# A graph-attention and mixture-of-experts kernel: the fine half of a split weight one step later, and the second norm's shift ahead of the row sum

### What does this kernel compute?

```python
def gnn(inp, adj, W1, W2, W3):
    h1, h2, h3 = inp @ W1, inp @ W2, inp @ W3
    e = leaky_relu(einsum('bnd,bmd->bnm', h1, h2), 0.2)
    e = where(adj[None] > 0, e, -1e12)
    return relu(softmax(e) @ h3)

def ffn(x, router_w, w1, w2, w3):
    probs = softmax(flat @ router_w.T)
    topk_probs, topk_idx = top_k(probs, 2)      # normalised to sum 1
    h = silu(flat @ w1[e].T) * (flat @ w3[e].T)
    return sum over the two experts e of gate[e] * (h @ w2[e].T)

x = x + gnn(layernorm(x), adj, W1, W2, W3)
x = x + ffn(layernorm(x), router_w, w1, w2, w3)
```

### What does the change do?

VectorE makes the fine half of expert e in step e + 3 instead of e + 2, while ScalarE still makes the coarse half in step e + 2; SyncE's store and reload move with the fine half. And `second_shift`, 14 or 15 short VectorE instructions, is called directly behind the `residual` that makes the statistics, ahead of the row sum and its reciprocal and of the first norm's statistics.

```diff
@@ SyncE
             for i in range(NB + 2):
-                e = i - SPLIT_FROM
+                e = i - SPLIT_FROM - 1
                 if 0 <= e < E:
                     sp.wait_ge(w_lo_set, e + 1)
@@ VectorE
                 if 0 <= i - 2 < NB:
                     residual(i - 2)
+                    if i - 2 == GROUPS[GROUP_OF[i - 2]][-1]:
+                        second_shift(GROUP_OF[i - 2])
                 if 0 <= b < NB:
                     dve.wait_ge(probs_set, b + 1)
                     wait(dve, att_set, b)
@@
-                if 0 <= i - 2 < NB and i - 2 == GROUPS[GROUP_OF[i - 2]][-1]:
-                    second_shift(GROUP_OF[i - 2])
                 for r in ROUTE_OF[i]:
                     route_on(r)
                 for k, step in NORM_STEP.items():
                     if step + 1 == i:
                         first_shift(k)
-                e = i - SPLIT_FROM
+                e = i - SPLIT_FROM - 1
                 if 0 <= e < E:
                     dve.wait_ge(w_hi_set, e + 1)
```

### Where does the old version spend its time?

One profiled execution on the slowest core, in us unless ns is written; L12 is line 12 of the kernel. 1 busy time (PEld: TensorE's weight loads), 2 busy tenths in 40 slices (PEclk: granted clock), 3 DMA queues, 4 the chain that ended last, 5 costly groups with the idle time before them and its releaser, 6 DMA issues.

```text
span 662.0 us, 8200 instructions
## 1 busy us (share of the span) xinstructions
PE 460.1 (70%) x2123; PEld 349.7 (53%) x2123; DVE 416.7 (63%) x1243; ACT 314.4 (47%) x653; POOL 390.5 (59%) x315
## 2 busy tenths in 40 slices
PE   4566657575768642103988899999989998997930
PEld 3455546363556531102666576766666676775720
DVE  4857755857778768710766576767767666773730
ACT  3455457465765723001544455555545554553520
POOL 4310540172765747771077787878778787687855
PEclk9766667666777755555999999999999999998975
DMA  8503536342221212236367787968879797787623
GB/s 213 153 18 108 194 102 190 112 173 103 81 72 58 69 41 64 101 135 244 121 171 194 197 200 196 214 177 203 197 210 207 192 202 193 185 185 204 107 25 27
DMA packets 59598, 96.62 MB, mean 146 GB/s; under 512 B 7072, under 2 KB 44320, under 8 KB 53536
## 3 DMA queue, kind: packets, MB, share of 16 engines
q1 hardware_dynamic: 32992, 77.34, 35.4%
q0 software_dynamic: 26560, 18.76, 19.5%
HBM read 61.75 MB, written 34.33 MB: 145 GB/s over the span
## 4 chain that ended last, share of the span: by engine, by line
POOL 31%; issue 18%; DMA 14%; DVE 14%; PE 11%; ACT 11%; SPq 1%; POOLq 0%; ACTq 0%; DVEq 0%
POOL out_dram L829 23%; DMA out_dram<-y_row,xt 12%; POOL sorted_rows L804 7%; ACT xn L416 3%; ACT rows L403 3%; PE ps L270 2%; DVE stats L535 2%; PE ps L271 1%; PE ps L272 1%; PE ps L311 1%; ACT w L472 1%; DVE low L650 1%; ACT att L458 1%; ACT rows L409 1%; PE ps L314 1%
## 5 line engine op out<-in xcount | busy, mean ns | idle before, releaser
L829 POOL DMA_INDIRECT out_dram<-y_row,xt x156 | 248.9, 1595 | 108.2 <-issue 45.2
L804 POOL DMA_INDIRECT sorted_rows<-rows,where x128 | 126.0, 985 | 134.5 <-DVEq L629 97.6
L496 ACT ACTIVATE act<-ps 128x512 f32<-128x512 f32 (+1 forms) x117 | 69.8, 596 | 156.3 <-PE ps L272 156.3
L742 DVE TENSOR_TENSOR hid<-ps,act 128x512 f32<-128x512 f32 (+1 forms) x117 | 80.7, 690 | 99.9 <-PE ps L272 99.6
L270 PE MATMUL ps<-x_hi,w 128*128 128x512 f32 (+1 forms) x234 | 99.7, 426 | 1.8 <-DMA w<-split_w 1.8
L272 PE MATMUL ps<-x_hi,w 128*128 128x512 f32 (+1 forms) x234 | 93.1, 398 | 0.0
L271 PE MATMUL ps<-x_lo,w 128*128 128x512 f32 (+1 forms) x234 | 92.8, 396 | 0.0
L724 DVE TENSOR_TENSOR hid_lo<-hid,hid_hi 128x512 fp32r<-128x512 f32 (+1 forms) x117 | 80.3, 687 | 9.3 <-ACT hid_hi L483 9.3
L483 ACT ACTIVATE hid_hi<-hid 128x512 fp32r<-128x512 f32 (+1 forms) x117 | 72.7, 623 | 0.0
L270 PE MATMUL ps<-hid_hi,w 128*128 128x512 f32 (+1 forms) x117 | 49.6, 424 | 21.4 <-ACT y_sb L488 21.4
L346 PE MATMUL ps<-ident,xt 128*128 128x128 f32 x156 | 24.8, 283 | 45.2 <-DMA xt<-sorted_rows 45.2
(11 more groups left out here) (142 smaller groups left out, 795.3 us busy)
## 6 DMA issues: line engine op xcount, KB each, us to landing
w<-split_w SPq DMA_DIRECT2D x39, 1066.0 KB, 6.0
xt<-sorted_rows SPq DMA_DIRECT2D x39, 260.0 KB, 2.9
split_w<-w SPq DMA_DIRECT2D x8, 1066.0 KB, 5.0
w_raw<-weights_dram SPq DMA_DIRECT2D x8, 533.0 KB, 6.1
x_in<-x_dram SPq DMA_DIRECT2D x16, 256.0 KB, 5.4
out_dram<-x_in SPq DMA_DIRECT2D x16, 256.0 KB, 4.4
out_dram<-y_row,xt POOLq DMA_INDIRECT x156, 4.7
sorted_rows<-fill SPq DMA_DIRECT2D x9, 260.0 KB, 2.8
```

Source lines behind the costliest of these rows:

```text
L496: SCA.activation(act[j % 2][0:m, :], h1_ps[j % 2][0:m, :], ACT.Silu).then_inc(act_set, 1)
L742: DVE.tensor_tensor(hid[j % 3][0:m, :], h3_ps[j % 2][0:m, :], act[j % 2][0:m, :], ALU.mult).then_inc(hid_set, 1)
L804: POOL.indirect_dma_start(out=sorted_rows, out_offset=bass.IndirectOffsetOnAxis(ap=where[k][r % SR][:, c:c + 1], axis=0), in_=rows[k][:, b ...
L829: POOL.indirect_dma_start(out=out, out_offset=bass.IndirectOffsetOnAxis(ap=xt[i % XR][:, g, C:C + 1].bitcast(i32), axis=0), in_=y_row[i % ...
```

### What were the times without the change?

| | |
|---|---|
| time, median of 3 runs | 663.21 us (661.94 to 664.76) |
| profiled execution | 663.8 us, span 662.0 us |
| mean granted TensorE clock | 0.822 |
| busy in the span | PE 460.1, DVE 416.7, POOL 390.5, ACT 314.4 us |
| coarse copy of a weight (L472, ACT) | 8 times, median 1087 ns, first starts at 45.9 us, last at 157.0 us |
| fine half (L680, DVE) | 8 times, median 1270 ns, 47.0 to 158.1 us |
| scatter of 128 rows (L804, POOL) | 128 times, 985 ns each |
| reload of a weight | 6.1 us from issue to landing |

### What was predicted before the run?

The loop of steps, not an engine's total, sets the time until the last norm. Seven split steps give 24 us, the step behind 2 more, less 3 to 4 for the first steps: about 22.5 gained, 640.5 us, range 634 to 649.

### Did it help?

Run time went down by 4.3%.

The changed kernel took 635.01 us (median of 4 runs, 634.13 to 636.19) against 663.48 us before: ratio 0.957, 95% interval 0.955 to 0.960. 28.5 us are gone, where 22.5 were forecast.

What follows compares the result with a forecast made beforehand.

Steps and rivals of the forecast that it cites:

- The main cause: In steps that split a weight, VectorE's wait for ScalarE's coarse half, 24.5 us in five steps, would go wholly.
- ScalarE's waits, for the scores and for the second norm's shift: ScalarE waits in turn: 17.9 us for the scores and, in steps with a second norm, 11.2 us for the shift.
- Two steps with a split would take 24.8 us instead of 31.76: Two steps that split a weight would take nearly the 24.44 us of two without one, say 24.8.
- VectorE would not keep up, with only 15 us gained: VectorE, busy some 22.7 us of two split steps, may not follow once nearly full; some 15 us gained.
- Seven steps of 15.9 us at 12.4, and the step behind them 2 more: Steps with coarse copies at 45.9 to 157.0 us give 24 us; the step behind the last split 2 more.
- the first steps' other work: First norms and two single-block groups in the first steps take 3 to 4 us off the gain.
- The term that was too small: Second norm's shift comes 0.87 us sooner, with row sum and reciprocal now behind it; nothing else named as passed.
- The second norm's shift would pay 0.87 us where ScalarE waits for it: In steps with a second norm, the shift comes 0.87 us sooner, as row sum and reciprocal stand behind it.
- The gain would arrive whole at the end: Every microsecond the steps lose before the third group from the end, scattered at 239.26 us, moves all that follows.
- The way to a slower kernel: Subtraction delays placing and next scores by 1.27 us in eight steps, weight reload a step late: 665 us; slower 0.02.

### Why was the prediction right, and where it fell short?

The prediction said faster, 640.5 us with a range of 634 to 649; measured were 635.01 us against 663.48.

**The main cause: VectorE stood still for a copy that ScalarE makes at the end of its step, and ScalarE then stood still for what VectorE owed it.** As forecast. In the kernel before, VectorE waited 24.5 us in five steps (90 to 170 us) for the coarse half, and ScalarE 17.9 us for the scores in the same stretch. With the fine half one step late and nothing else changed, the kernel took 639.1 us against 663.9 in the same runs: 24.75 of some 28.5 us. When only a wait for the fresh coarse half was put back into the full change, unused, the kernel took 646.6 us: that wait alone cost 11.6 us. With the subtraction too back in its old step, only the shift staying early, it took 656.2 us, 9.6 us more. That is near eight times the 1.27 us of the subtraction (10.2), so what the copy's result needed on VectorE counted too, though the single steps differ by -0.2 to 2.2 us and not evenly by 1.27.

The prediction named ScalarE's waits, for the scores and for the second norm's shift, but not all that lies between the copy and them. The chain of work in the trace of the kernel before, 109 to 141 us, shows two forms of it. In the step with a second norm it runs from the copy over the subtraction and the scores to the residual, the statistics and the shift, for which ScalarE waits (3.73 us before 119.83), and through its two norms to the next copy. In the step without one it runs from the copy over the subtraction, the placing of the routed rows (127.2 to 129.2 us) and the scores to the exponentials, TensorE's products (3.9 us) and ScalarE's attention and norm.

The reason is visible in the order of rows, TensorE's product that the next scores need and then VectorE's:

```profile
133.44 1.92 PE L327 MATMUL ps<-xnT,qT 128*128 128x128 f32 x8
...
141.16 1.27 DVE L680 TENSOR_TENSOR w<-w_raw,w 128x1066 fp32r<-128x1066 f32 x1 [7.25 <-ACT w L472]
142.46 0.86 DVE L650 TENSOR_TENSOR low<-ps,cap 64x256 f32<-64x256 f32 x2
```

VectorE idled 7.25 us ahead of the subtraction at 141.16 us while the scores of the next block, whose input was there from 135.4 us on, stood behind it. By the Trainium skill's page "PSUM — Partial Sum Buffer", section "Engine vs sequencer instructions", the queues of ScalarE, VectorE and GpSimd are strictly first in, first out. The traces agree: in the kernel with the unused wait the scores stand behind 4.29 us of idle time.

```profile
86.87 0.86 DVE L650 TENSOR_TENSOR low<-ps,cap 64x256 f32<-64x256 f32 x2 [4.29 <-ACT w L472]
```

A part of the gain may have come through TensorE's clock, which the prediction did not name. In the two steps with a split the granted clock was 0.66 of full speed before and 0.79 after, and the same 94 products were busy 21.07 us and then 17.83. TensorE's work on the chain was 3.9 us before and 6.9 us after; an estimate from these times and that ratio is 0.6 to 1.3 of the 7.1 us that the two steps gained. No run held the clock apart from the waiting, so this share stays open.

**Two steps with a split would take 24.8 us instead of 31.76.** Right: 24.66 us. That VectorE would not keep up, with only 15 us gained, did not happen. The prediction called it busy for 22.7 us of such a pair; that is the 31.76 us less its two waits for the copy (7.25 and 1.84), with the short gaps between instructions in it, and its busy time was 20.82 us. In these two steps of the changed kernel it is busy 20.63 us, and TensorE's products now end some of its waits: 2.09 us at 116.86.

**Seven steps of 15.9 us at 12.4, and the step behind them 2 more.** Nearly right. The first and the last coarse copy stood 111.1 us apart and now stand 89.7 apart (40.37 to 130.03), 12.8 per step, 21.5 us less, where 24 less 3 to 4 for the first steps' other work were forecast; and from the last copy to the start of step 11, the first without any split work, it is 2.7 us less.

**The term that was too small is the shift's place in step 2.** The prediction counted only the row sum and its reciprocal, 0.87 us, as what stood ahead of the second norm's shift, and began its sum at the first coarse copy, 45.9 us. The first part of step 2 lies before it. There the second norm's shift stood behind the first norm's statistics and moments of four blocks, 33.26 to 37.45 us, and ScalarE idled 3.73 us for it. The first copy now starts at 40.37 us, 5.5 us sooner, 0.7 of which the step had already when it began, which the change does not explain. So the profiled gain is 5.5 us up to the first copy, 21.5 between the copies and 2.7 behind them, 29.6 together, where the forecast had 0, 20 to 21 and 2. With the shift moved alone the kernel took 656.2 us, 7.7 us less; with it left in its old place and the fine half late, 639.1 us, 4.1 us more than with both, and step 3 began at 46.89 us instead of 41.70. The missed term thus explains 4 to 5 of the 6 us that the forecast was short. That the first norm's statistics stand ahead of the shift could be read from the diff, which moves the call past them too.

**The second norm's shift would pay 0.87 us where ScalarE waits for it.** Right in size for the step itself, but little of it lasted: with the shift alone early, steps 7 and 9 went from 16.64 and 16.96 to 15.87 and 16.08 us, and the steps behind them were 0.4 and 0.6 us longer. Once the fine half is late this is worth nothing there, as ScalarE finds the shift ready. That is one reason why the 24.75 us of the late fine half alone and the 7.7 us of the early shift alone make about 28.5 together and not 32.4.

**The gain would arrive whole at the end.** Right: the scatters of the third group from the end start 29.7 us sooner and the span is 29.6 us shorter. GpSimd still waits 8.45 us ahead of them, so it took nothing of the gain.

**The way to a slower kernel**, a reload too late and the subtraction ahead of the placing, did not come about. No wait of ScalarE for a load or a store of a weight stands in the waits after, and the scatters of the group of blocks 2 and 3, which GpSimd waits for longest, begin at 106.88 instead of 129.56 us.

### What carries over to other kernels?

When a producer works at the end of its step and the consumer on another engine takes the result in the same step, the consumer stalls with all that stands behind it, and pays the stall back to the producer as its own input comes late: take side work of this kind a whole step later, if the buffers allow it. What it is worth is not the sum of the waits but the length of the loop's step with the work and without it, read at the same instruction; here 31.8 against 24.4 us for two steps. And when a call is moved, list everything that it passes in every step, also what runs in a few steps only: the one step in which such work stood ahead of the shift gave 4.8 of the 29.6 us by which the profiled span shrank.

### What did the runs show of the hardware?

A chain of dependent instructions on tiny tiles took about as long as far larger work here. From start to start of two rows of the shift's iteration on 128x4 elements lie 0.20 us, and its 15 instructions take 2.9 us (32.00 to 34.93), nearly as much as the sixteen statistics of 128x128 elements next to it, 3.16 us. One instruction of 128x4 shows 0.16 us, the subtraction of 128x1066 1.27 us. By the Trainium skill's page "VectorE: DVE Perf Modes", section "The TRN2 errata — SBUF-src ops pay a fixed extra latency per instruction", an fp32 `tensor_tensor` add of N elements takes (N + 151)/0.96 ns; an estimate from that page is 161 ns for 4 elements and 1268 ns for 1066. The kernel before agrees with both, though it multiplies and subtracts: 0.16 us, and 1269 to 1271 ns.

The late fine half ran a little faster than this: 1237 to 1262 ns, median 1250, where all eight took 1269 to 1271 before. With the wait put back behind it, it took 1239 to 1265 ns, and with the subtraction back in its old step, right behind the wait for the copy, 1269 to 1271. So the longer time goes with an idle VectorE just ahead of it; why is open, and 20 ns in eight steps carry nothing here.

The granted clock rose when the steps grew tighter: for the two steps with a split it was 0.66 before and 0.79 after, near the 0.78 of the steps without one, and with the unused wait, which makes the two steps 27.92 us long, 0.74. It is a mean over the two levels, 1.2 and 2.4 GHz. TensorE's products were busy 21.07 of 31.76 us before, 17.83 of 24.66 us after.
